# Rewriting a selective-scan and quantized-product layer: channel-major input, prefix exponents and scan inputs from TensorE, turned states summed with diagonals

**Profiler page.** How to read it: one execution, slowest core, us unless ns; L and a number is a source line. 1 busy time by engine, 2 the same in 40 slices (tenths; PEclk the granted TensorE clock), 3 DMA queues, 4 the chain that set the end, 5 groups by cost and what they waited for, 6 DMA issues and landing times.

```text
span 7582.4 us, 27156 instructions; the slowest of 8 cores (7513.1 to 7582.4 us)
## 1 busy us (share of the span) xinstructions
PE 1461.9 (19%) x5664; PEld 545.3 (7%) x5664; DVE 3693.3 (49%) x4200; ACT 1520.4 (20%) x1258; POOL 0.2 (0%) x4
## 2 busy tenths in 40 slices
PE   1010000100005210000002222222222225601651
PEld 0000000000001000000000000000000012201220
DVE  1222222222220117999968888888888740034002
ACT  0000000000000334555532222222222210011001
POOL 0000000000000000000000000000000000000000
PEclk9999999999997555555555555555555557755775
DMA  2455545555456441000030000000000133243233
GB/s 55 66 67 73 67 76 67 72 70 65 75 66 170 153 164 46 17 17 20 17 51 17 17 17 17 17 17 17 17 17 13 50 105 95 80 130 104 87 100 114
DMA packets 450787, 474.66 MB, mean 63 GB/s; under 512 B 263936, under 2 KB 349952, under 8 KB 446240
## 3 DMA queue, kind: packets, MB, share of 16 engines
q1 hardware_dynamic: 450624, 472.93, 28.7%
HBM read 330.10 MB, written 142.75 MB: 62 GB/s over the span
## 4 chain that ended last, share of the span: by engine, by line
issue 26%; DMA 22%; DVE 20%; PE 12%; SPq 10%; ACT 8%; DVEq 1%; ACTq 0%
PE ps_big L917 6%; SPq L221 5%; ACT slab L653 3%; DMA slab<-wq_st 3%; DVE slab L675 3%; DMA fd<-x_all 3%; DMA fc<-W 2%; DMA fa<-x_all 2%; SPq L292 2%; DMA gd_st<-slab 2%; DVE st L231 2%; DMA slab<-gd_st 2%; DMA f16a<-f_st 2%; PE ps_tr L272 2%; DMA slab<-xT_st 2%
## 5 line engine op out<-in xcount | busy, mean ns | idle before, releaser
L683 DVE TENSOR_TENSOR_SCAN slab<-slab,carry 128x1024 bf16<-128x1024 bf16 x512 | 1174.3, 2335 | 0.0
L653 ACT ACTIVATE slab<-slab,A_sb 128x1024 bf16<-128x1024 bf16 x512 | 556.4, 1139 | 1550.7 <-DMA slab<-gd_st 1218.2
L729 PE MATMUL py<-slab,ident_sb 128*128 128x512 bf16 x1024 | 497.6, 614 | 1283.0 <-DVE slab L692 1283.0
L590 ACT ACTIVATE slab<-fc,bias,A_sb 128x1024 bf16<-128x1024 f32 x512 | 583.0, 1227 | 438.0 <-DVE bias L564 438.0
L621 DVE SCALAR_TENSOR_TENSOR slab<-slab 128x1024 bf16<-128x1024 bf16 x512 | 604.9, 1218 | 6.7 <-ACT slab L590 6.7
L917 PE MATMUL ps_big<-slab 128*128 128x512 bf16 x2048 | 478.9, 399 | 326.1 <-DMA slab<-wq_st 326.1
L675 DVE TENSOR_TENSOR slab<-slab 128x1024 bf16<-128x1024 bf16 x512 | 339.8, 684 | 271.9 <-DMA slab<-gd_st 271.9
L932 DVE TENSOR_TENSOR fc<-ps_big,wsrep 128x512 f32<-128x512 f32 x64 | 39.7, 684 | 769.0 <-PE ps_big L917 769.0
L272 PE MATMUL ps_tr<-ident_sb,slab 128*128 128x128 bf16 x1024 | 129.3, 305 | 1349.5 <-DVE slab L264 1257.9
L692 DVE TENSOR_TENSOR slab<-slab 128x1024 bf16<-128x1024 bf16 x512 | 335.1, 675 | 0.0
L613 DVE TENSOR_TENSOR slab<-slab 128x1024 bf16<-128x1024 bf16 x512 | 329.6, 684 | 0.6 <-DVE bias L564 0.4
(11 more groups left out here) (89 smaller groups left out, 1503.4 us busy)
## 6 DMA issues: line engine op xcount, KB each, us to landing
slab<-wq_st SPq DMA_DIRECT2D x64, 1024.0 KB, 10.8
slab<-xT_st SPq DMA_DIRECT2D x96, 512.0 KB, 3.6
fb<-W SPq DMA_DIRECT2D x128, 256.0 KB, 7.4
wq_st<-slab SPq DMA_DIRECT2D x32, 1024.0 KB, 16.1
fc<-W SPq DMA_DIRECT2D x128, 256.0 KB, 19.1
fa<-x_all SPq DMA_DIRECT2D x32, 512.0 KB, 21.2
xT_st<-slab SPq DMA_DIRECT2D x16, 1024.0 KB, 7.9
fd<-x_all SPq DMA_DIRECT2D x32, 512.0 KB, 22.8
```

The lines of the kernel that those rows point to most:

```text
L590: sfin(s.activation(slab[:, qb + k * P : qb + (k + 1) * P], fc[:, 0:P], AF.Exp, scale=A_sb[:, dt * N + n : dt * N + n + 1], bias=bias16[:, ...
L653: sfin(s.activation(slab[:, qb + k * P : qb + (k + 1) * P], slab[:, o_dt_ : o_dt_ + P], AF.Exp, scale=A_sb[:, dt * N + n : dt * N + n + 1]))
L683: return nc.vector.tensor_tensor_scan(slab[:, ph_ : ph_ + P], slab[:, qb + k * P : qb + (k + 1) * P], slab[:, pb_ : pb_ + P], carry[:, dt ...
L729: i = t.matmul(py0[:, qq * QL : (qq + 1) * QL], ident[:], slab[:, pg + qq * QL : pg + (qq + 1) * QL], start=False, stop=(n == N - 1))
```

**Old kernel.**

| what | us |
|---|---|
| median of three timed runs | 7592.17 (7589.25 to 7595.93) |
| span of the profiled execution, slowest core | 7582.4 |
| spans of the eight cores | 7513.1 to 7582.4 |
| VectorE busy | 3693.3 (49%) |
| ScalarE busy | 1520.4 (20%) |
| TensorE busy | 1461.9 (19%) |
| GpSimd busy | 0.2 (0%) |

**Reference program.**

```python
def attn(x, A_log, D, x_proj_w, dt_proj_w, dt_proj_b):
    A = -jnp.exp(A_log)                                   # [4096, 16]
    xp = jnp.einsum('bld,rd->blr', x, x_proj_w)           # 128 + 16 + 16
    dt_in, B, C = xp[..., :128], xp[..., 128:144], xp[..., 144:]
    dt = jax.nn.softplus(jnp.einsum('blr,dr->bld', dt_in, dt_proj_w) + dt_proj_b)
    dA = jnp.exp(dt[..., None] * A)
    dBx = dt[..., None] * B[:, :, None, :] * x[..., None]
    # scan over time: h = dA_t * h + dBx_t ; y_t = sum_n h[d, n] * C_t[n]
    return y + D * x

def ffn(a, weight):                                       # weight [4096, 4096]
    w_scale = max(abs(weight), axis=-1) / 127;  w_q = round(weight / w_scale)
    a_scale = max(abs(a), axis=-1) / 127;       x_q = round(a / a_scale)
    return ((x_q @ w_q.T) * a_scale * w_scale.T).astype(float16)

x = layernorm(x + attn(x, ...))
x = layernorm(x + ffn(x, weight))
```

**Modification.** The kernel is new from top to bottom. The host hands x over channel-major (and, for the half before a core's own, in reversed time), beside the own rows. The front loads x in float32 once, casts it, and multiplies it by the projections. Then one loop of steps runs over the 512 pairs of channel block and state, two pipelines in one: `g` runs 22 steps ahead and makes the state at the middle of the sequence, `s` scans the own half.

- For `g`: TensorE multiplies the cumulative sum of dt by diagonals of A (float32r), ScalarE takes the exponential of 1024 columns, GpSimd multiplies it by the turned u, TensorE contracts it with B over time.
- For `s`: ScalarE takes the exponential, TensorE multiplies turned u by diagonals of B into PSUM, VectorE scans it from there in two halves, a DMA turns the 128 x 1024 states, and TensorE multiplies them by diagonals of C, adding up in PSUM over the 16 states.
- The last stage is one list of loads, statistics, turns by DMA and products, ordered by hand; weight rows are quantized there, once.

```diff
+            for i in range(nD):                       # SyncE: front, 1 MB each
+                sy.dma_start(out=xraw[i % 4][:], in_=xT[i]).then_inc(xr_ld[i % 4], 16)
...
+            for s, g in steps():                      # SyncE: the loop
+                if q < nD - 1 and u == 8:
+                    u_turn(q + 1, 0)
+                if q < nD - 1 and u == 13:
+                    u_turn(q + 1, 1)
+                t = s - 1
+                if 0 <= t < NS:
+                    sy.wait_ge(s_done, k_of(t, 1) + 1)
+                    if t >= 4:
+                        sy.wait_ge(y_step, t - 3)
+                    sy.dma_start_transpose(
+                        out=bass.AP(ht[t % 4], 0, [[1024, 128], [128, 8], [1, 128]]),
+                        in_=hb[t % 4][:]).then_inc(ht_ld[t % 4], 16)
...
+                g_.wait_ge(z_done, z_of_e(g) + 1)     # GpSimd: the loop
+                g_.tensor_tensor(
+                    bass.AP(gb[g % 3], 0, [[1024, 128], [128, 8], [1, 128]]),
+                    bass.AP(eb[g % 3], 0, [[1024, 128], [128, 8], [1, 128]]),
+                    bass.AP(utp[q % 2], (u // 2) * 128, [[1024, 128], [0, 8], [1, 128]]),
+                    OP.mult).then_inc(g_done, 1)
+                if q < nD - 1:
+                    if u == 1:
+                        diag_d(q + 1)
+                    if 2 <= u <= 5:
+                        diag_a(q + 1, u - 2)
+                    if u == 7:
+                        make_u(q + 1, 0)
+                    if u == 12:
+                        make_u(q + 1, 1)
+                    if u == 14 and q < nD - 2:
+                        load_x(q + 2)
...
+                    sc.activation(ab[s % 5][:], dto[i % 3][:], AF.Exp,     # ScalarE: the loop
+                                  scale=A_sb[:, s:s + 1]).then_inc(a_full, 1)
...
+                    sc.wait_ge(z_full, z_of_e(g) + 1)
+                    if g >= 3:
+                        sc.wait_ge(g_done, g - 2)
+                    sc.activation(eb[g % 3][:], pz, AF.Exp).then_inc(z_done, 1)
+                    # at four of 16 steps also half a softplus: soft_exp or soft_ln
...
+            def scan(t, h):                           # VectorE: scan(s, 0), then scan(s - 1, 1)
+                o_b = O_B + (k % 3) * 512
+                v.tensor_tensor_scan(hb[t % 4][:, h * 512:(h + 1) * 512], ab[t % 5][:, h * 512:(h + 1) * 512],
+                                     ps[:, o_b:o_b + 512], first, OP.mult, OP.add).then_inc(s_done, 1)
...
+            def fill_b(t, h):                         # TensorE: twice a step
+                for c in range(4):
+                    m = t_.matmul(ps[:, o_b + c * 128:o_b + (c + 1) * 128], uto[i % 3][:, tt * 128:(tt + 1) * 128],
+                                  dB[:, (tt * N + n) * 128:(tt * N + n + 1) * 128], start=True, stop=True)
...
+                    t_.wait_ge(z_done, z_of_e(g))     # prefix exponents, pz is one buffer of 1024
+                    for c in range(2):
+                        m = t_.matmul(pz[:, c * 512:(c + 1) * 512], sx[q % 2][:, tt * 128:(tt + 1) * 128],
+                                      dA[q % 2][:, half * 1024 + c * 512:half * 1024 + (c + 1) * 512],
+                                      start=True, stop=True)
...
+                    for c in range(2):                # contraction with B, g - 3
+                        m = t_.matmul(ps[32 * j:32 * j + 32, O_H:O_H + 512], bct[:, tt * 32:tt * 32 + 32],
+                                      gb[gh % 3][:, c * 512:(c + 1) * 512], start=(tt == 0), stop=(tt == 7),
+                                      tile_position=(0, 32 * j), skip_group_check=True)
...
+                    t_.wait_ge(ht_ld[t % 4], 16 * (t // 4 + 1))    # y, s - 3
+                    for tt in range(nTT):
+                        m = t_.matmul(py[:, tt * 128:(tt + 1) * 128],
+                                      dC[:, (tt * N + n) * 128:(tt * N + n + 1) * 128],
+                                      ht[t % 4][:, tt * 128:(tt + 1) * 128], start=False, stop=(n == N - 1),
+                                      skip_group_check=True)
...
+                for kd in range(nD):                  # the last stage: 64 products of 32
+                    m = t_.matmul(ps[:, (f % 6) * 512:(f % 6 + 1) * 512],
+                                  xqT[:, tt * D + kd * 128:tt * D + (kd + 1) * 128],
+                                  wT[jg % 2][:, kd * 512:(kd + 1) * 512], start=(kd == 0), stop=(kd == nD - 1))
```

More of the change, by code:

```diff
@@ L1 @@
-import os
 import numpy as np
@@ L62, in _build @@
[L62 to L145, removed]
@@ new lines, in _, with turn @@
+            sy.wait_ge(y_ev, nD)
+            sy.dma_start(
+                out=bass.AP(y_hbm.tensor, (nD - 1) * 128, [[D, 128], [128 * D, nTT], [1, 128]]),
+                in_=bass.AP(ysb[(nD - 1) % 2], 0, [[1024, 128], [128, nTT], [1, 128]]),
+            ).then_inc(y_st[(nD - 1) % 2], 16)
+            def turn(o):
+                sy.wait_ge(q_done, qidx[o] + 1)
+                if o[0] == "L":
+                    sy.dma_start_transpose(
+                        out=bass.AP(xqT, o[1] * D, [[nTT * D, 128], [128, nD], [1, 128]]),
+                        in_=qb[kidx[o] % 2][:]).then_inc(xq_t[o[1]], 16)
+                else:
+                    jg = o[1] // 4
+                    if jg >= 2:
+                        sy.wait_ge(mm_done, max(fidx[(jg - 2, tt)] for tt in range(nTT)) + 1)
+                    sy.dma_start_transpose(
+                        out=bass.AP(wT[jg % 2], (o[1] % 4) * 128, [[nD * 512, 128], [512, nD], [1, 128]]),
+                        in_=qb[kidx[o] % 2][:]).then_inc(w_t[o[1] % 4], 16)
@@ new lines, in _ @@
+            for o in order:
+                if o[0] == "F" and o[1] < nJG - 1:
+                    f = fidx[(o[1], o[2])]
+                    sy.wait_ge(ev_done, f + 1)
+                    sy.dma_start(out=f_hbm[o[2], :, o[1] * 512:(o[1] + 1) * 512],
+                                 in_=fo[f % 4][:]).then_inc(fo_st[f % 4], 16)
+                if o[0] == "w":
+                    turn(("W", o[1]))
+                if o[0] == "m":
+                    turn(("L", o[1]))
+                if o[0] == "l":
+                    k = kidx[("L", o[1])]
+                    sy.wait_ge(act1, k + 1)
+                    sy.dma_start(out=xm_hbm[o[1]], in_=raw[k % 3][:]).then_inc(xm_st[o[1]], 16)
+                if o[0] == "n":
+                    k = kidx[("N", o[1])]
+                    sy.wait_ge(act1, k + 1)
+                    sy.dma_start(out=out_hbm[o[1] * 128:(o[1] + 1) * 128, :], in_=raw[k % 3][:]).then_inc(
+                        out_st[k % 3], 16)
@@ L166, in _ @@
         @blk.vector
         def _(v):
[L168 to L180, removed]
-            @blk.vector
-            def _(v, dt=dt):
-                v.wait_ge(m_ld, C["ld"])
-                v.tensor_copy(slab[:, 2 * D + dt * 128 : 2 * D + (dt + 1) * 128], fb[:, 0:R])
-                vdone(v)
@@ new lines, in _ @@
+            for i in range(nD):
+                v.wait_ge(xr_ld[i % 4], 16 * (i // 4 + 1))
+                if i >= 2:
+                    v.wait_ge(f_mm, i - 1)
+                v.tensor_copy(xbf[i % 2][:, 1024:2048], xraw[i % 4][:, 1024:2048]).then_inc(f_cv, 1)
+            v.wait_ge(f_mm, nD)
+            v.tensor_copy(bct[:], ps[:, 2048:2560])
+            v.tensor_copy(bcf[:], ps[:, 2304:2560]).then_inc(f_bc, 1)
+            v.tensor_copy(dtin[:, 1024:2048], ps[:, 1024:2048]).then_inc(f_ev, 1)
@@ new lines, in cumsum @@
+            def cumsum(i):
+                v.wait_ge(dt_done, 2 * i + 1)
+                if i >= 2:
+                    v.wait_ge(z_full, z_of_e(N * (i - 2) + N - 1) + 1)
+                v.tensor_tensor_scan(sx[i % 2][:, 1:1024], ones[:, 0:1023], dtp[:, 0:1023], 0.0,
+                                     OP.mult, OP.add).then_inc(cum_done, 1)
+            v.wait_ge(f_bc, 1)
+            v.wait_ge(k_const, 2)
+            for n in range(N):
+                for tt in range(nTT):
+                    i = v.tensor_scalar(dB[:, (tt * N + n) * 128:(tt * N + n + 1) * 128], ident[:],
+                                        bcf[:, tt * 32 + n:tt * 32 + n + 1], None, OP.mult)
+                i.then_inc(k_dB, 1)
+                if n == 3:
+                    cumsum(0)
@@ new lines, in _ @@
+            for n in range(N):
+                for tt in range(nTT):
+                    i = v.tensor_scalar(dC[:, (tt * N + n) * 128:(tt * N + n + 1) * 128], ident[:],
+                                        bcf[:, tt * 32 + 16 + n:tt * 32 + 17 + n], None, OP.mult)
+                i.then_inc(k_dC, 1)
+            def scan(t, h):
+                i = t // N
+                k = k_of(t, h)
+                v.wait_ge(a_full, t + 1)
+                v.wait_ge(b_full, k + 1)
+                if h == 0:
+                    v.wait_ge(hi_done, i + 1)
+                    first = hini[i % 2][:, t % N:t % N + 1]
+                    if t >= 4:
```

(136 more changed lines are left out.)

1355 lines of the change are left out of this document (471 added, 884 removed).

**After the run.** New time over old: 0.4111, so faster.

The kernel after takes 3124.26 us (median of four runs, 3110.75 to 3129.31), against 7594.05 us of the kernel before in the same job: a ratio of 0.4111 (95% interval 0.4101 to 0.4120), 4470 us less. The forecast was 2490 us with a range of 2150 to 3250.

What follows compares the result with a forecast made beforehand. The prediction took a loop step of 3.1 us, a little over ScalarE's 2.73 us, as the bound: 534 steps 1655 us, plus 230 in front and 600 behind, sum 2485, so 2490 us predicted, range 2150 to 3250.

Steps and rivals of the forecast that it cites:

- The three terms: Whole kernel: front 230 us, loop of 534 steps 1655 us, last stage 600 us, summing to 2485 us.
- The front, forecast 230 us: Before the loop: 33.5 MB of x at 170 GB/s take 197 us, with constants and first projections 230.
- The loop, forecast 1655 us: Merged loop over channel-and-state pairs: 534 steps at 3.1 us each, 1655 us.
- ScalarE's floor: Loop step: two exponentials of 1024 columns and a sixteenth of five more such passes, 2.73 us of ScalarE.
- its two paces: Loop step, TensorE's about 4096 columns: 1.9 us at 0.23 us per 512, or 3.7 to 4 us at the slower pace.
- the single buffer of the prefix exponents: Loop: prefix exponents have one buffer, so ScalarE at times waits for about 1 us of products.
- the estimate of 2.9 us a step: Loop, GpSimd's work per step, drawn from the skill's 4497 ns for a float32 addition of 2048 columns.
- The last stage, forecast 600 us: Behind the loop: TensorE's 479 us of products, with VectorE's maxima and norms before the first and after the last, 600.
- The 120 us around them: Last stage, beside TensorE's products: VectorE's maxima of 4.4 us and the norms ahead of the first and behind the last.
- The way to slower: Loop: DMA turns of 256 KB at 16.1 us, 544 in line about 8760 us, 9600 in all; chance 3 in 100.

**Why the prediction was right in direction and range, and low in its number.**

**The main cause of the 4470 us** is that the stage which did nothing but prepare operands is gone: the 2890 us before the first prefix exponential (the first one that the state at the middle needs) became 153 us. In the kernel before each 128 rows of x and of the weight passed one after another through a load, VectorE, TensorE's turn and a store, those of the weight also through ScalarE. With 28 of the 32 weight tiles left out there, the kernel before took 6068.3 instead of 7585.8 us, 54.2 us a tile; the tiles hold some 1700 us of the stage by that price (32 x 54.2). The other thousand, x and its products, was not measured alone. A part of that is not hidden but off the chip: the host now hands x over already turned, which the device time does not count. The new kernel still quantizes every weight row, beside the products: between 2640 and 2940 us TensorE is busy for 270 of 300 us. The merged scans bring 977 us. Of VectorE's work there, the products with B and C in the own half were measured alone: with them left out the kernel before took 7012.2 us, 574 us less, and its own half shortened by 615 us. The third stage brings 744 us. The forecast had the order of these terms right: most of the gain was put on the stages that were no longer in line. The range is another matter. The three terms were off by -77, +478 and +238 us, and nothing in the sum stands for the 640 us that it lacks. The upper bound of 3250 us was not worked out from anything, so that 3124 us lies below it is owed to its width.

**The front, forecast 230 us, took 153.** It was priced by the best rate of the trace before, 170 GB/s. In this stage of the new kernel, with loads of 1 MB and four in flight, the core moved 250 GB/s.

**The loop, forecast 1655 us, took 2133: the step that failed.** The prediction put the step "at 3.1 us, a little over ScalarE's floor", as if the engines would overlap up to the one with the most work. It was 4.0 us with no engine over 68% busy. The work of the engines was not far off: ScalarE had 2.26 us a step (2.73 forecast), VectorE 2.67 (2.5 forecast), and TensorE 2.65, between the 1.9 and the 3.7 to 4 us of its two paces. So ScalarE was not the busiest, and no engine's work comes to 3.1 us. What was missed is that every engine works through its queue in order, and that the order ties the two pipelines into a ring: decay exponential, scan, TensorE's next products, prefix products, prefix exponential, next decay exponential. Moving the decay exponential one step ahead, with no work taken away, took 243 us off (2881.3 us). Leaving out the handover of the state at the middle, once in 16 steps, took 156 us off (2968.5 us), although its work on any one engine is at most 1.9 us a block, 60 us in all: its three pieces stand in line, with the queues behind them. Both together gave 2801.0 us, a loop of 3.34 us a step, so these two account for about 350 of the 478 us by which the loop was mis-sized. Of the rest, some 33 us are one stall at the start of the loop, which the prediction did not have: the prefix products of the second block wait for a cumulative sum that stands in VectorE's queue behind the building of the diagonals.

```profile
225.95 2.27 DVE L531 TENSOR_TENSOR_SCAN sx<-ones,dtp 128x1023 fp32r<-128x1023 bf16 x1
228.66 1.19 PE L732 MATMUL ps<-dA,sx 128*128 128x512 f32 x2 [33.28 <-DVE sx L531]
```

What the other 90 us or so consist of was not tested. With both edits half of the steps were down to 2.35 us, and the scan waited 284 us for a buffer whose state was still to be turned.

The prediction named the single buffer of the prefix exponents and its waits of about 1 us. That was right as a place and too small as a price: ScalarE waited there 802 us in the loop, 1.5 us a step. A part of that is the ring: with the decay exponential made earlier TensorE's wait for the scan fell from 444 to 62 us and this wait to 527 us, and with the handover left out too to 444. A part is the single buffer itself: in the first steps, where the loop makes prefix exponentials alone, ScalarE waits some 1.5 us for each.

GpSimd's multiplication had no row before; for 1024 columns it took 2127 ns in the median and 2243 on the average, and GpSimd was busy for 1448.5 us of the loop, 2.7 us a step. The Trainium skill's "GPSIMD Engine Reference" (section 3.1) states 4497 ns for an addition of 2048 columns of float32, 2.2 ns a column. The trace is close to it, 2127 / 1024 = 2.08 ns in bf16, and so was the estimate of 2.9 us a step drawn from it. GpSimd did not set the step: the same multiplications ran in a loop that was 256 us shorter once the decay was made earlier.

**The last stage, forecast 600 us, took 838.** TensorE's products were sized right, 466 us. The 120 us around them were not: the windows of the last stage in the kernel after show TensorE almost idle for 105 us, then busy for 105 of 248, and idle again for the last 84. In the 248 us it waited 142.6 us for quantized rows of the first norm that the DMA had still to turn. (Each row: start:end, length, busy us and instructions of TensorE, its weight loads, VectorE, ScalarE and GpSimd, granted clock, DMA share, GB/s.)

```profile
2287.00:2392.00 105.00, 2.28 (x9) 1.92 (x10) 60.23 (x61) 28.43 (x15) 7.43 (x11) 0.50 0.82 267
2392.00:2640.00 248.00, 105.44 (x420) 44.17 (x419) 138.31 (x141) 76.46 (x37) 9.47 (x18) 0.71 0.89 243
2640.00:2940.00 300.00, 269.53 (x1234) 123.11 (x1233) 149.19 (x163) 72.47 (x20) 10.41 (x19) 0.95 0.84 221
2940.00:3040.00 100.00, 97.20 (x454) 44.30 (x452) 52.07 (x59) 24.93 (x15) 5.27 (x10) 1.00 0.75 223
3040.00:3124.00 84.00, 0.00 (x0) 0.00 (x0) 51.41 (x59) 22.95 (x20) 3.16 (x6) 0.52 0.79 273
```

The prediction counted no bytes there, yet the stage moves 200 MB, 239 GB/s. With 29.4 MB of the weight's loads left out the kernel took 3076.9 us, 47 us less, where 29.4 MB at that rate are 123 us; so the transfers are a part of it, and how the rest divides between waits and transfers stays open.

**The way to slower** that the prediction named, turns of 256 KB at 16 us each, did not come: a turned state landed 3.1 us after its issue (median), and the issuing queue was held for 1.23 us. The Trainium skill's "DMA: Bandwidth & Descriptors" ("Latency and other measured facts") states 261 GB/s for a DMA transpose with a non-contiguous middle dimension. No run here keeps the queue full of turns, so none shows that rate.

**What to carry to other kernels.**

The stage that only prepared operands was worth more here than the passes saved on the busiest engine: look first at what stands in line, with every engine idle in turn. When a kernel becomes one loop over several engines, the largest sum of work is only a floor; follow one dependency around the in-order queues and count how many steps it takes to come back. A value that can be made one step earlier at no cost cut such a ring here, and a handover that crossed between two engines cost more than its own work on either, since the queues behind it waited.

**What the runs showed of the hardware that was not expected.**

Float32r products ran at nearly the pace of bf16 ones: two of 512 columns took 0.70 us where the granted clock was 1.00 and 1.20 us where it was 0.58, and eight bf16 products of 128 columns in the same two stretches 0.62 and 1.04 us. Two half scans out of PSUM took 1273 + 1255 ns against 2335 ns for a whole one from SBUF, 8% more; no run tells the halving from the source.

The cumulative sum on VectorE took 2274 ns at its shortest and 3883 at its longest. In the kernel after it and a GpSimd multiplication that overlaps with it slowed each other down: 3.22 instead of 2.27 us, and 4.12 instead of 2.13 us.

```profile
448.88 2.13 POOL L351 TENSOR_TENSOR gb<-eb,utp 128x1024 bf16<-128x1024 bf16 x1 [1.20 <-PE ps L758]
...
452.03 3.22 DVE L531 TENSOR_TENSOR_SCAN sx<-ones,dtp 128x1023 fp32r<-128x1023 bf16 x1
453.05 4.12 POOL L351 TENSOR_TENSOR gb<-eb,utp 128x1024 bf16<-128x1024 bf16 x1
```

The two cumulative sums with no GpSimd work beside them took 2.27 us. The other 30 took about 2.14 us and, on top, as long as the multiplication that was running when they started still had to go. All 30 GpSimd operations of more than 2.4 us started during one of these sums and took 4.1 us. So in this trace the one that comes second gets almost nowhere until the first is done. With the decay exponential one step earlier another GpSimd operation came to stand beside the sum, and now that one took 4.11 us:

```profile
424.68 2.65 DVE L532 TENSOR_TENSOR_SCAN sx<-ones,dtp 128x1023 fp32r<-128x1023 bf16 x1
...
425.14 4.11 POOL L311 TENSOR_TENSOR uu<-dtp,xp 128x1024 bf16<-128x1024 f32 x1
```

The scans out of PSUM show no such spread (1245 to 1282 ns) beside the same GpSimd work. Why the one slows and the other does not was not tested.
